# Moving the product of a selection and the hidden values from VectorE to ScalarE and GpSimd, in six of eight sequences

### What does this kernel compute?

```python
x = x + linear_attention(layernorm(x))
xn = layernorm(x)
h = gelu(einsum('ebkd,edh->ebkh', gathered(xn), W1) + b1)   # 8 experts, 32 hidden values each
o = einsum('ebkh,ehd->ebkd', h, W2) + b2
x = x + scattered(o)                 # each expert takes S//2 = 128 tokens of a sequence
# in the kernel: x += (h_all * chosen) @ W2 + chosen @ b2, h_all: 256 hidden values of all tokens
x = x + softmax_attention(layernorm(x))   # 16 heads of 64, causal
x = x + second_expert_layer(layernorm(x))
```

### What was edited?

For sequences 2 to 7 ACT copies the spread selection from bank 7 into `hm`, right after the exponentials of the step, and POOL multiplies `hm` in place by `hs`, right after the causal zeros. The head values now wait for ACT's copy (`s3_ms`), and the product with W2 waits for POOL's (`s3_hm`). Sequences 0 and 1 stay on DVE. The other terms, tiles and orders are as they were.

```diff
@@ gpsimd @@
+            def choose(i):
+
+                work, b = next_slot(i)
+                if work == "spread" and b >= 2:
+                    pool.wait_ge(s["s3_ms"], b - 1)
+                    pool.wait_ge(s["s3_g"], b + 1)
+                    pool.tensor_tensor(hm[:, b % 2], hm[:, b % 2], hs[:, b], ALU.mult).then_inc(s["s3_hm"], 1)
...
-            a_steps(pool, (causal_zeros, root3))
+            a_steps(pool, (causal_zeros, choose, root3))
@@ scalar @@
             def slot(i):
 
                 work, b = next_slot(i)
+                if work == "spread" and b >= 2:
+                    act.wait_ge(s["s3_m"], b + 1)
+                    act.wait_ge(s["s3_o"], b - 1)
+                    act.copy(hm[:, b % 2], PS[:, 7, :].rearrange("p (n t) -> p n t", n=2)).then_inc(s["s3_ms"], 1)
@@ vector @@
             def choose(b, bank):
 
                 v.wait_ge(s["s3_g"], b + 1)
-                if b >= 2:
-                    v.wait_ge(s["s3_o"], b - 1)
                 v.wait_ge(s["s3_m"], b + 1)
                 v.tensor_tensor(hm[:, b % 2], PS[:, bank, :].rearrange("p (n t) -> p n t", n=2), hs[:, b], ALU.mult).then_inc(s["s3_hm"], 1)
...
-                if work == "spread":
+                if work == "spread" and b < 2:
                     choose(b, 7)
@@ tensor @@
                 work, n = next_slot(i)
-                for name in {"spread": ("s3_hm",), "outputs": ("s3_res",), "turn": ("s3_hi", "s3_lo"),
+                if work == "spread" and n >= 2:
+                    pe.wait_ge(s["s3_ms"], n - 1)
+                for name in {"spread": ("s3_hm",) if n == 1 else (), "outputs": ("s3_res",), "turn": ("s3_hi", "s3_lo"),
                              "turn3": ("a3_xs", "a3_hi", "a3_lo"), "logits3": ("a3_lgs",), None: ()}[work]:
                     pe.wait_ge(s[name], n + 1)
```

More of the change, by code:

```diff
@@ L162, in build @@
             s2_vec s2_d s2_e s2_rt s2_rT s2_sel
-            s3_b2 s3_h s3_g s3_m s3_hm s3_o s3_xn s3_xT s3_hi s3_lo s3_vec
+            s3_b2 s3_h s3_g s3_m s3_ms s3_hm s3_o s3_xn s3_xT s3_hi s3_lo s3_vec
             m_fold m_kv m_kvs m_p m_32 m_hi m_lo
```

### What did one profiled run look like?

The page is one execution under the profiler, slowest core; times in us unless marked ns, Lnnn a source line. Parts: engine busy times, 40 slices in busy tenths (PEclk is TensorE's granted clock), DMA queues, the critical chain, the costliest instruction groups (busy, mean ns, idle before and its releaser), DMA issues.

```text
span 568.1 us, 9705 instructions
## 1 busy us (share of the span) xinstructions
PE 514.2 (91%) x3250; PEld 437.9 (77%) x3250; DVE 403.6 (71%) x1076; ACT 270.4 (48%) x670; POOL 183.3 (32%) x284
## 2 busy tenths in 40 slices
PE   2998896884899999999999999999999998999995
PEld 1555554763689899899899898898999887889784
DVE  4599988485257677677676676776677875688773
ACT  1233333573356466566566466565566653212120
POOL 3557865144012121121121211121121211456565
PEclk9999999696699999999999999999999999999998
DMA  7410000000000000000000000000000000000000
GB/s 174 155 25 23 22 24 0 2 1 1 0 1 1 1 2 1 1 2 1 2 0 2 1 1 1 2 0 1 2 2 1 1 1 1 2 20 9 10 18 20
DMA packets 6912, 7.62 MB, mean 13 GB/s; under 512 B 1872, under 2 KB 6032, under 8 KB 6864
## 3 DMA queue, kind: packets, MB, share of 16 engines
q1 hardware_dynamic: 6864, 7.01, 4.3%
HBM read 5.96 MB, written 1.05 MB: 12 GB/s over the span
## 4 chain that ended last, share of the span: by engine, by line
PE 73%; DVE 16%; issue 4%; ACT 2%; POOL 2%; DMA 1%; SPq 0%; POOLq 0%; DVEq 0%; ACTq 0%
PE PS L1282 13%; PE PS L266 13%; PE PS L268 11%; PE PS L267 11%; PE PS L1238 5%; PE PS L1090 3%; PE PS L1080 3%; PE PS L1240 3%; PE PS L1078 2%; PE PS L1195 1%; PE PS L1059 1%; DVE rank L781 1%; PE PS L1251 1%; DVE top L780 1%; DVE mid L697 1%
## 5 line engine op out<-in xcount | busy, mean ns | idle before, releaser
L402 POOL TENSOR_SCALAR_AFFINE_SELECT pT<-pT 128x256 f32<-128x256 f32 x128 | 49.2, 408 | 228.1 <-ACT pT L542 228.1
L554 ACT CAST q_hi<-PS 1x128 fp32r<-1x128 f32 x256 | 66.2, 259 | 100.9 <-PE PS L1251 98.7
L1282 PE MATMUL PS<-U,pT 128*128 128x129 f32 x768 | 96.3, 275 | 0.3 <-DVE X L852 0.3
L1282 PEld LDWEIGHTS PS<-U,pT 128*128 128x128 f32 x768 | 91.7, 193 | 0.4 <-issue 0.4
L852 DVE SCALAR_TENSOR_TENSOR X<-PS,rden,X 128x128 f32<-128x128 f32 x256 | 78.1, 347 | 4.5
L824 DVE TENSOR_TENSOR q_lo<-PS,q_hi 128x512 fp32r<-128x512 f32 x64 | 44.3, 692 | 41.3 <-ACT q_hi L533 40.9
L835 DVE TENSOR_REDUCE negm<-PS 128x2 f32<-128x512 f32 x64 | 44.4, 693 | 39.2 <-PE PS L1240 39.1
L542 ACT ACTIVATE pT<-PS 128x768 f32<-128x768 f32 x64 | 52.0, 812 | 24.8 <-PE PS L268 24.5
L1238 PE MATMUL PS<-x_hi,q_hi 128*128 128x256 f32 (+1 forms) x256 | 47.9, 298 | 0.0
L266 PE MATMUL PS<-q_lo,x_hi 128*128 128x512 f32 (+1 forms) x128 | 44.3, 346 | 0.5 <-ACT q_hi L554 0.5
L267 PE MATMUL PS<-q_hi,x_lo 128*128 128x512 f32 (+1 forms) x128 | 43.5, 340 | 0.0
(11 more groups left out here) (203 smaller groups left out, 1207.9 us busy)
## 6 DMA issues: line engine op xcount, KB each, us to landing
U<-in_wraw SPq DMA_DIRECT2D x4, 512.0 KB, 5.6
wstage<-in_wcut SPq DMA_DIRECT2D x16, 104.0 KB, 2.0
out<-X SPq DMA_DIRECT2D x8, 128.0 KB, 1.9
X<-in_x SPq DMA_DIRECT2D x1, 640.0 KB, 5.8
X<-in_x SPq DMA_DIRECT2D x1, 256.0 KB, 3.9
expand<-in_c_expand SPq DMA_DIRECT2D x1, 256.0 KB, 3.9
wqkv<-in_wqkv SPq DMA_DIRECT2D x1, 192.0 KB, 2.4
X<-in_x SPq DMA_DIRECT2D x1, 128.0 KB, 2.5
```

What stands on the lines that cost most here:

```text
L402: last = pool.affine_select(out=blk, in_=blk, compare_op=ALU.is_ge, fill=0.0, base=0, pattern=[[0, 2], [1, 128]], channel_multiplier=-1)
L554: last = act.copy(q_hi[0:1, k % RING, h, 128 * c:128 * c + 128], PS[row:row + 1, 1, 0:128])
L1282: last = pe.matmul(Y[:, h, c, :], pT[:, k % 2, o:o + 128], u129[:, p // 2 % RING, kt, 2 * (p % 2) + h, :], start=(kt == 0), stop=(kt == c))
```

### How long did it take before?

| | |
|---|---|
| time, median of 3 runs | 567.93 us (567.91 to 569.52) |
| profiled execution | 569.79 us, its span 568.1 us |
| PE busy | 514.2 us (91%) |
| DVE busy | 403.6 us (71%) |
| ACT busy | 270.4 us (48%) |
| POOL busy | 183.3 us (32%) |
| chain that ended last, by engine | PE 73%, DVE 16%, issue 4%, ACT 2%, POOL 2% |
| product into `hm` on DVE (L792) | 8 of 681 to 692 ns, started from 134.7 to 397.0 us |
| waits of PE's head values for it | 2.4 us in all, 7 times |

### Faster or slower?

The kernel now needs 0.71% less time.

| | before | after |
|---|---|---|
| time, median of 6 runs each | 567.92 us (567.72 to 569.52) | 565.29 us (563.64 to 566.01) |
| ratio after / before | | 0.9929, 95% interval 0.9905 to 0.9954 |
| profiled execution, its span | 569.79 us, 568.1 us | 563.64 us, 561.9 us |
| PE, DVE, ACT, POOL busy | 514.2, 403.6, 270.4, 183.3 us | 514.1, 398.6, 272.0, 190.1 us |
| chain that ended last, PE and DVE | 73%, 16% | 78%, 12% |

The kernel is 0.5 to 1.0% faster.

A forecast was written before the change was run, and what follows sets the result against it. The prediction took PE to bound the second attention. Six steps x 0.58 = 3.5 us off 567.9 gave 564.4, put at 564.6 for a little that the next steps may take back; range 563.8 to 566.6 us.

The forecast's parts named there:

- The size: Spread steps of the second attention: copy of maxima to scores shrinks from 1.79 to 1.21 us, 0.58 us gained in each.
- DVE's 0.68 us: Spread steps: the gain is not DVE's 0.68 us, since the maxima never stood behind the product and come no earlier.
- ACT's room: Spread steps: ACT's 0.59 us copy fits its 1.83 us idle before the maxima, ends before DVE's row maxima, delays nothing.
- POOL's room: Spread steps: POOL's product takes about 1.27 us, needed only by the next step's slot, leaving over a microsecond.
- The way to the other side: Spread steps: POOL's product delays DVE's second row maximum; maxima about 1.1 us later, kernel about 571.3 us; given little chance.

### Why was the prediction right?

The prediction was 564.6 us, 563.8 to 566.6; the median was 565.29 in the first comparison and 564.75 when the changed kernel was run again.

**The main cause.** In six steps of the attention loop (the spread steps) PE spreads a 0/1 selection into bank 7 of the matmul memory; an ordinary step has no such work. PE must not overwrite bank 7 with the head values before the spread selection has been read out of it. Before, the reader was DVE's product, queued behind two row maxima, and PE stood still for it in each spread step (2.0 us of idle time in six waits). Now the reader is ACT's copy, which is done a microsecond before PE wants the bank (in one step, copy over at 390.58, head values at 391.66 us). What is gained is the early release of the bank, and not the work taken off DVE. Three kernels, each with one thing changed, show it:
- with the product left on DVE but moved ahead of the row maxima, and nothing given to ACT or POOL, the kernel took 564.94 us, ratio 0.9930 to the kernel before;
- with ACT's copy and the product back on DVE at its old place, 566.09 us, ratio 0.9936, and the stretch from the first spread for sequence 2 to the end lasted 375.0 us, as with the change (375.1; before 378.6);
- with DVE relieved but the head values made to wait for POOL's product, 569.05 us against 568.99 before: nothing was gained.

**The size.** The forecast took the distance from ACT's copy of the transposed row maxima to PE's next transposed scores, 1.79 us in a spread step and 1.21 in an ordinary one, and multiplied the 0.58 us by six: 3.5 us. The trace after has 1.21 or 1.22 us in all six spread steps, and the stretch from the first of them to the end is 378.6 - 375.1 = 3.5 us shorter. It was right to compare with an ordinary step and not to count DVE's 0.68 us: the maxima still arrive when they did, and PE's work between them and the scores bounds the step. The wait that the profile shows before the head values, 0.34 us a step, is less than the gain, since it counts only from the end of the transpose of the maxima, which PE otherwise overlaps. By the starts, the head values began 0.62 us behind the transpose before (397.80 - 397.18) and 0.04 after (391.66 - 391.62), which is the 0.58.

**ACT's room.** The forecast said that the copy fits into ACT's idle time before the maxima (1.83 us of it, for 0.59). It took 0.58 us, ACT then still stood idle for 1.36, and the maxima come as early after the spread as before: 391.94 - 389.19 = 2.75 us, where it was 397.50 - 394.76 = 2.74.

**POOL's room.** The product was put at 1.27 us from a subtraction of the same size; it took 1.27 in the median of its six executions. The forecast left it over a microsecond of room before the next step's slot. In the last spread step it ended at 392.16, 2.05 us before the first matmul that reads it (394.21), and no one waited for it.

**The way to the other side**, that POOL's product would hold up DVE's second row maximum, did not come: the row maximum (391.09 to 391.50) ran inside the product (390.90 to 392.16) and took 0.41 us, where it had taken 0.42. The sum of the heads (1.26 us for four, before 1.25) overlapped the product for only 0.12 us and says little. The Trainium skill (SBUF — State Buffer, "Who interferes with whom") says that VectorE and GpSimd contend only through one shared pair of ports, which a VectorE instruction with at most one SBUF input, outside its two-port modes, does not use. The trace agrees: the row maximum reads the matmul memory and has no input in SBUF.

**What was left out.** The forecast treated the part ahead of the attention as fixed. It is not: in six traces of five kernels that are the same up to there, it ended either at about 187 or at about 189.7 us. That scatter is nearly as large as the gain. It is the likely reason that the median fell by 2.6 us in the first comparison (567.92 to 565.29) and by 4.2 in the second (568.99 to 564.75), while the traces give 3.5 for the change itself. It is not all of the scatter: the 30 runs of the kernel before reach from 566.78 to 572.37 us, which is more than two groups 2.7 us apart can give, and no trace of the rest was kept. So the gain of 3.5 us that the forecast worked out is borne out to 0.1 us by the traces, and that the second median lies within 0.2 us of the forecast time is in part luck: the kernel before took 1.1 us longer beside it than the 567.9 the forecast started from.

### What carries over to other kernels?

When an engine waits to overwrite a buffer, ask for the cheapest way to end the last read of it: a copy by an idle engine, or the same work earlier in the reader's queue. Here that second way, a move of one DVE instruction of 0.68 us into the 0.76 us of idle time ahead of the row maxima, gave the same time without a copy or a third engine. And where a step has an undisturbed twin in the same loop, the difference between the two, taken on the chain that binds, sizes the gain better than the duration of the instruction that is moved.

### What did the runs show of the hardware?

**DVE's comparisons beside a busy POOL.** The two comparisons that end the selection of the first expert layer, ahead of the attention loop, do the same work in every kernel. In the kernel before, DVE's (first two lines) against POOL's (third), by the timeline:

```profile
131.61 1.01 DVE L782 TENSOR_SCALAR selb<-rank 64x256 bf16<-64x256 f32 x1
132.54 1.34 DVE L783 TENSOR_SCALAR self<-rank 64x256 f32<-64x256 f32 x1
...
128.64 5.10 POOL L380 TENSOR_TENSOR N_lo<-made,N_hi 128x512 fp32r<-128x512 f32 x4
```

and in the changed kernel:

```profile
130.53 0.50 DVE L794 TENSOR_SCALAR selb<-rank 64x256 bf16<-64x256 f32 x1
130.96 0.28 DVE L795 TENSOR_SCALAR self<-rank 64x256 f32<-64x256 f32 x1
...
128.40 2.49 POOL L380 TENSOR_TENSOR N_lo<-made,N_hi 128x512 fp32r<-128x512 f32 x2 [0.80 <-ACT N_hi L509]
131.70 2.49 POOL L380 TENSOR_TENSOR N_lo<-made,N_hi 128x512 fp32r<-128x512 f32 x2 [0.81 <-ACT N_hi L509]
```

Beside POOL's four subtractions in a row the pair ends at 133.88, 2.27 us after its start; in the gap that POOL leaves between 130.89 and 131.70 (all but the first 0.36 us of the pair falls in it) it takes 0.71 us. All six traces have one picture or the other. In both a comparison that met a subtraction ended 0.14 us behind the end of that subtraction: the second one at 133.88, behind POOL's fourth at 133.74, and the first one at 131.03, behind POOL's second at 130.89. The Trainium skill (SBUF — State Buffer, "Who interferes with whom") says that `tensor_scalar` can run in a two-port mode and that whoever issues second is then blocked for the other's whole instruction; these rows agree with it. No run here varied this alone, so that POOL is the cause is read from the timing and not shown by an experiment.

**The gap came with a slower PE.** The granted clock by stretches of 2 us (length, PE busy, count, then the clock as a share of 2.4 GHz), before:

```profile
126.00:128.00 2.00, 1.93 (x16) 1.00 0.01 4
128.00:130.00 2.00, 1.43 (x11) 1.00 0.00 0
```

and after:

```profile
126.00:128.00 2.00, 2.00 (x14) 0.50 0.01 4
128.00:130.00 2.00, 1.76 (x11) 0.50 0.00 0
```

In the changed kernel's trace PE was already at 1.2 GHz there, where the kernel before was granted 2.4 GHz. The 16 matmuls ahead of the gap and the copy by ACT that follows them, before:

```profile
128.64 2.36 PE L1156 MATMUL PS<-U,kvT 64*128 64x128 f32 x16 [0.47 <-ACT N_hi L501]
...
129.99 0.59 ACT L500 COPY made<-PS 128x512 f32<-128x512 f32 x1 [0.26 <-POOL N_lo L380]
```

and after:

```profile
128.40 3.06 PE L1166 MATMUL PS<-U,kvT 64*128 64x128 f32 x16 [0.23 <-ACT N_hi L509]
...
130.48 0.58 ACT L508 COPY made<-PS 128x512 f32<-128x512 f32 x1 [1.21 <-PE PS L1166]
```

The matmuls took 3.06 us instead of 2.36, ACT waited for them and no longer for POOL, POOL stood idle for 0.81 us, ended by ACT, and DVE's comparisons met that gap. Lower clock and earlier end go together here, with means of 0.963 to 0.964 in the three early traces and 0.967 in the three late ones; this too is read from the traces and was not varied.

That accounts for 2.27 - 0.71 = 1.56 us of the lead of 2.6 at the first touched spread. The other 1.1 us were there before: the comparisons began at 130.53 us after and at 131.61 before. A lead of 1.2 us was there already in the first stage, where DVE's instruction L691 began at 28.64 us before and the same one, L703, at 27.43 after. What sets that first part was not tried and stays open.
